# Layer-0 attention: score chunks alternate with half chunks of transposed scores, value products in one block

**Profile.** One profiled execution on the slowest core, in us unless ns is written; L12 is line 12 of the kernel. 1 busy time (PEld: TensorE's weight loads), 2 busy tenths in 40 slices (PEclk: granted clock), 3 DMA queues, 4 the chain that ended last, 5 costly groups with the idle time before them and its releaser, 6 DMA issues. The chain is left out here.

```text
span 3276.8 us, 47767 instructions
## 1 busy us (share of the span) xinstructions
PE 2696.3 (82%) x16994; PEld 1748.3 (53%) x16994; DVE 1857.3 (57%) x5243; ACT 1684.0 (51%) x3718; POOL 727.2 (22%) x732
## 2 busy tenths in 40 slices
PE   5886799999994579999999999999999999983011
PEld 2443334433433446776777777777767776763010
DVE  2321777777761245555555555555555555554997
ACT  2443577777770055555555555555555555541110
POOL 3665021122112411111111111111111111101436
PEclk9988799999997789999999999999999999996555
DMA  2444433333314530000000000000000000001013
GB/s 80 155 134 130 128 116 107 108 109 110 107 50 153 180 110 3 3 3 10 3 11 3 4 9 4 3 11 3 11 3 4 9 3 4 3 4 62 26 40 114
DMA packets 127699, 174.34 MB, mean 53 GB/s; under 512 B 19312, under 2 KB 100592, under 8 KB 127344
## 3 DMA queue, kind: packets, MB, share of 16 engines
q1 hardware_dynamic: 119280, 162.43, 16.1%
q0 software_dynamic: 8192, 8.94, 1.0%
HBM read 115.21 MB, written 56.10 MB: 52 GB/s over the span
## 5 line engine op out<-in xcount | busy, mean ns | idle before, releaser
L732 DVE CUSTOM_DVE_ANT_0 a_masked<-ps,a_behind 128x128 bf16<-128x128 f32 (+3 forms) x1024 | 446.7, 487 | 138.8 <-PE ps L618 137.3
L704 ACT ACTIVATE a_p<-ps 128x1024 f32<-128x1024 f32 (+2 forms) x384 | 337.8, 881 | 150.3 <-PE ps L643 148.6
L1407 DVE TENSOR_TENSOR m_mem<-ps,m_mem 128x516 f32<-128x516 f32 x224 | 155.8, 695 | 392.8 <-PE ps L1153 392.8
L1038 POOL TENSOR_TENSOR m_pr<-m_pr,m_prec 128x512 f32<-128x512 f32 x128 | 133.0, 1039 | 988.0 <-DVE m_prec L1379 988.0
L1290 ACT ACTIVATE m_am<-ps,m_rd 64x128 f32<-64x128 f32 x896 | 251.5, 355 | 108.3 <-DVE m_rd L1396 106.0
L1153 PEld LDWEIGHTS ps<-m_delta,m_kn 128*128 128x128 f32 x1792 | 231.6, 193 | 139.1 <-issue 92.4
L618 PE MATMUL ps<-a_k,a_q 96*128 96x128 bf16 (+3 forms) x1024 | 233.1, 309 | 83.0 <-DVE a_rowmax L732 46.5
L1153 PE MATMUL ps<-m_delta,m_kn 128*128 128x129 f32 x1792 | 246.9, 280 | 24.8 <-DVE m_delta L1402 24.8
L1080 PE MATMUL ps<-m_xT,m_wk 128*128 128x512 f32 x512 | 262.2, 595 | 0.0
L1080 PE MATMUL ps<-m_xT,m_wq 128*128 128x512 f32 x512 | 243.2, 598 | 10.1 <-issue 8.8
L598 POOL DMA_DIRECT2D outs<-a_o x256 | 127.9, 506 | 547.9 <-ACT a_o L691 528.2
(11 more groups left out here) (238 smaller groups left out, 5053.0 us busy)
## 6 DMA issues: line engine op xcount, KB each, us to landing
parts<-p_part SPq DMA_DIRECT2D x192, 128.0 KB
a_q<-parts SPq DMA_DIRECT2D x64, 192.0 KB
a_k<-parts SPq DMA_DIRECT2D x64, 192.0 KB
values<-p_v SPq DMA_DIRECT2D x16, 544.0 KB, 4.7
a_v<-values SPq DMA_DIRECT2D x64, 136.0 KB
outs<-a_o POOLq DMA_DIRECT2D x256, 34.0 KB, 2.2
a_q<-parts SPq DMA_DIRECT2D x64, 128.0 KB
a_k<-parts SPq DMA_DIRECT2D x64, 128.0 KB
```

What stands on the lines that cost most here:

```text
L704: nc.scalar.activation(pt[u % 2][:, h0:h0 + n, START[k]:START[k + 1]], src, ACT.Exp, scale=float(HD) ** -0.5).then_inc(exp_done, 1)
L732: last = nc.vector.tensor_tensor_reduce(masked[:, to:to + wide], ps[:, 4 + at % 2, h * wide:(h + 1) * wide], behind[:, S - wide:S], 1.0, - ...
L1407: nc.vector.tensor_tensor(mem[:, :, :], region(0, WB), mem[:, :, :], ALU.add).then_inc(mem_ready, 1)
```

**Old kernel.**

- median of 3 runs: 3277.49 us (3273.44 to 3283.75)
- time of the profiled execution: 3278.63 us
- its span: 3276.8 us
- PE busy: 2696.3 us (82%)
- DVE busy: 1857.3 us (57%)
- ACT busy: 1684.0 us (51%)
- attention stage, 400 to 600 us: PE, DVE, ACT busy: 185.07, 153.57, 154.04 us of 200
- TensorE clock there: 1.00 of full speed

**Reference program.**

```python
scores = jnp.einsum('bqhd,bkhd->bhqk', q, k) / jnp.sqrt(jnp.float32(HD))
scores = jnp.where(causal[None, None], scores, jnp.float32(-1000000000.0))
probs = jax.nn.softmax(scores, axis=-1)
out = jnp.einsum('bhqk,bkhd->bqhd', probs, v).reshape(b, s, HID)
...
x = x + s * g
```

**Modification.** The order of TensorE's queue within a unit changes, nothing that it computes. Write T for a half of a transposed chunk (what fits one PSUM bank; there are 11), S for a plain score chunk, M for the transposition of the maxima and V for a value block. Before, a unit was T T S S, T T M S S, T T V S S, T T V S S, T T V S S, T V S. Now it is T S five times and once more, with M between the fourth T and its S, then V V V V, and then T S five times. The copy of the maxima on ScalarE stays where it was, behind the third exponential.

```diff
-    S_AT = ((0, 1), (2, 3), (4, 5), (6, 7), (8, 9), (10,))
-    MAX_AT, PV_AT = 1, 2
+    HALVES = tuple((c, i) for c, (k, _, n) in enumerate(E_CHUNKS) for i in range(1 if n * (S - k * P) <= S else 2))
+    MAX_AT, PV_AT = 3, 5
...
-            def turned_score(u, c):
+            def turned_score(u, c, half):
                 slot, (k, h0, n), at = u % NSLOT, E_CHUNKS[c], u * N_E + c
-                if c == 0:
+                if c == 0 and half == 0:
                     pe.wait_ge(m_placed, u + 1)
-                if at >= 2:
+                if at >= 2 and half == 0:
                     pe.wait_ge(exp_done, at - 1)
                 wide = S - k * P
-                each = S // wide
-                for lo in range(0, n, each):
-                    bank, heads = 2 * (at % 2) + lo // each, min(each, n)
...
-                last.then_inc(st_ready, 1)
+                heads = min(S // wide, n)
+                lo, bank = half * heads, 2 * (at % 2) + half
...
+                if lo + heads == n:
+                    last.then_inc(st_ready, 1)
...
-                for c in range(N_E):
-                    turned_score(u, c)
-                    if c == MAX_AT and u + 1 < NU:
+                for i, (c, half) in enumerate(HALVES):
+                    turned_score(u, c, half)
+                    if i == MAX_AT and u + 1 < NU:
                         turn_max(u + 1)
-                    if u and c >= PV_AT:
-                        values(u - 1, c - PV_AT)
                     if u + 2 < NU:
-                        for i in S_AT[c]:
-                            score(u + 2, i)
+                        score(u + 2, i)
+                    if u and i == PV_AT:
+                        for k in range(NBLK):
+                            values(u - 1, k)
...
-                    if c == MAX_AT + 1 and u + 1 < NU:
+                    if c == 2 and u + 1 < NU:
                         copy_max(u + 1)
```

More of the change, by code:

```diff
@@ L627, in turn_max @@
                 last.then_inc(mt_ready, 1)
-            def turned_score(u, c):
+            def turned_score(u, c, half):
                 slot, (k, h0, n), at = u % NSLOT, E_CHUNKS[c], u * N_E + c
-                if c == 0:
+                if c == 0 and half == 0:
                     pe.wait_ge(m_placed, u + 1)
-                if at >= 2:
+                if at >= 2 and half == 0:
                     pe.wait_ge(exp_done, at - 1)
                 wide = S - k * P
-                each = S // wide
-                for lo in range(0, n, each):
-                    bank, heads = 2 * (at % 2) + lo // each, min(each, n)
[L639 to L644, removed]
-                last.then_inc(st_ready, 1)
+                heads = min(S // wide, n)
+                lo, bank = half * heads, 2 * (at % 2) + half
+                for h in range(heads):
+                    nc.tensor.matmul(ps[:, bank, h * wide:(h + 1) * wide], ks[slot][0:STACK + MROWS, h0 + lo + h, k * P:(k + 1) * P],
+                                     qs[slot][0:STACK + MROWS, h0 + lo + h, k * P:S], start=(h == 0), stop=False, skip_group_check=True)
+                diagonal = ps[:, bank, 0:heads * wide].rearrange("p (h c) -> p h c", h=heads)[:, :, 0:P]
+                last = nc.tensor.matmul(diagonal, w["ident_b"][:, :], w["mask_kq"][:, :].unsqueeze(1).broadcast_to([P, heads, P]),
+                                        start=False, stop=True, skip_group_check=True)
+                if lo + heads == n:
+                    last.then_inc(st_ready, 1)
             def values(u, k):
```

**Effect.** The edit hardly moved the run time (+0.18%).

The change made the kernel slightly slower: 3281.22 us (3277.45 to 3285.48, 20 runs) against 3274.57 us (3269.98 to 3283.75, 20 runs) before, a ratio of 1.0018 with a 95% interval of 1.0011 to 1.0025. That is 6.7 us, or about 0.1 us for each of the 64 units.

A forecast was written before the change was run, and what follows sets the result against it. TensorE and VectorE bound each other: 2.6 us of pause and round trips against 2.2 us of idle, less about 0.2 us of tails, makes 0.2 us more per unit, 14 us over 64 units: 3291 us, 8 in 10 between 3270 and 3317.

The forecast's parts named there:

- bare readouts: VectorE readout tails that the old pauses exposed in each attention unit; predicted to fall away, saving about 0.2 us a unit.
- What bounds the stage: Attention stage: TensorE and VectorE hold each other up; VectorE idles 2.2 us a unit, all before score chunks.
- ScalarE isn't in the way: Pause of the value blocks: ScalarE's 1.87 us copy falls under the value blocks, so it adds nothing.
- 2.3 us of idle in the one pause: Four value blocks together: VectorE, with about 0.55 us of work buffered, idles some 2.3 us once a unit.
- the round trip of a bank: Score chunks outside the pause: waiting for a PSUM bank to be read and refilled adds 0.2 to 0.35 us a unit.
- The rival to the forecast: Old round trips stalled TensorE more, value blocks run at column rate: 9.75 us units, 3265 us; over 0.3% faster given 0.17.

**Why the prediction had the right direction, by luck, and too large a step.**

**Main cause.** In the attention stage the unit of work is set by VectorE's row maxima plus the pauses in which TensorE runs value products. The change swapped three pauses of 2.14 us in all for one of 2.38 us and left two bare readouts of 0.08 us out. These nearly cancel, and the unit went from 9.94 to 10.02 us. What makes it longer is a new wait inside the one pause: its first value block must wait for ScalarE's copy out of bank 6, 0.18 us a unit. With that copy moved one exponential earlier the changed kernel's unit is 9.84 us and the kernel 0.9981 times the old one (3269.55 against 3275.72 us); the same move in the old kernel does nothing (0.9997). Without that wait the change makes the kernel faster. Half of the change is worse than none: with the blocks grouped and the pairs kept the unit is 10.14 us, with alternation and the blocks spread 10.13 us, though by the timeline the latter has the same wait in it.

**What bounds the stage: right.** The prediction said that VectorE and TensorE hold each other up and that VectorE's idles are the pauses of the value blocks. With the first value block run twice, VectorE's idle in the pause grew by 0.86 us and the kernel took 1.0178 times the old time. About 0.67 us more TensorE work per unit, put where TensorE waited for VectorE anyway, cost nothing (1.0017, as the change itself), with TensorE busy 190.05 us of 200.

**The first step that failed: "ScalarE isn't in the way", 0 us.** The prediction gave 2.3 us of idle in the one pause; it was 2.38 us, so this number looked right. It took the value blocks for 2.3 to 2.45 us, and they hold TensorE for 2.28 us. But it looked only at ScalarE's 1.87 us copy of the maxima. The other copy, 0.59 us out of bank 6, came to lie just ahead of the block: it ends at 649.83 where the last score chunk ends at 649.87. Its 0.18 us stood in no term; the pause without it is 2.20 us.

**The second step that failed: the round trip of a bank, 0.2 to 0.35 us a unit.** The prediction read 0.62 us from the end of a readout (643.20) to the next use of the bank (643.82) in the kernel before, of which 0.19 us lie between the readout's end and the start of the next score product (643.39). But in the old order a value block stood in TensorE's queue just there, and by this row TensorE ran it until 643.46:

```profile
643.05 0.41 PE L656 MATMUL ps<-a_p,a_v 128*17 128x128 f32 x8
```

The score product started 0.07 us ahead of that end. In the changed kernel the product starts 0.06 us after the readout's end (643.40 to 643.46), the bank is in use again after 0.53 us, and VectorE goes from one 512-wide chunk to the next in 0.61 us with no gap. The steps that stay above what VectorE itself needs (0.48 us from one 384-wide chunk to the next) are 0.03 us on one such chunk and 0.06 us before the first of them, 0.09 us a unit in all. And the kernel before had already paid as much: there that step from 643.12 to 643.82 is 0.70 us, 0.09 us above 0.61. So the term that was put at 0.2 to 0.35 us comes to nothing.

**The sum again.** By the timelines VectorE's idle went from 2.14 us (0.96, 0.60 and 0.58) to 2.38 us, two bare readouts of 0.08 us fell away (0.16 us; the prediction had about 0.2), and the round trips cost 0.09 us before and after. That is 0.24 - 0.16 = 0.08 us a unit, 5 us in all, where the prediction added up 0.2 us a unit and about 14 us (0.2 times 64 is 12.8) and 6.7 us were measured.

**The direction was luck.** The two errors pull opposite ways. With the round trips at what they measure and ScalarE out of the way, as the prediction held it to be, the same sum gives 2.20 - 2.14 - 0.16, or 0.10 us a unit less than before, a faster kernel. So did the run with the copy moved: 0.9981. The changed kernel is slower only through the wait that the prediction ruled out.

**The rival to the forecast** was that the old order's round trips stalled more than counted, for 9.75 us a unit. The mechanism exists, but it is small in the old order: 0.09 us a unit there, and 0.36 us with the blocks grouped and the pairs kept. Against that last kernel alternation is worth much: 10.14 us a unit with pairs, 9.84 us with alternation and the copy early, two kernels in neither of which a block waits for the copy.

What stays open is part of the last 0.09 us: why the first 384-wide chunk after the turning of the maxima comes 0.06 us late was read from the timeline (the product starts at 648.53, behind the turning that starts at 648.21) and not tried.

**What to carry to other kernels.**

When two engines pass buffers back and forth, split the unit into stretches where one of them is never idle and pauses where it is. Work of the other engine was paid in full in the second here, and free in the first where it fitted into a wait of that engine. Judge an order as a whole: here each half of the change by itself made the unit 0.19 to 0.20 us longer, and both together 0.08. When work is gathered into one block, check every wait of its first instruction against its new start, also those that had time to spare before (the copy out of bank 6 ended 0.61 us ahead of the block in the old order); a one-line move of a 0.59 us copy turned 1.0018 into 0.9981. And take a latency only from a place where the engine that is released had nothing left in its queue.

**What the runs showed of the hardware.**

- A wait of TensorE for ScalarE can stand in the profile as issue time. The value block in the changed kernel shows 0.32 us of issue, with the copy early 0.17 us; the 0.15 us between them belong to the wait, and VectorE's pause shrank by 0.18 us.
- From the end of VectorE's readout to the start of TensorE's next product into the bank 0.06 us pass when TensorE is free (643.40 to 643.46 in the changed kernel). From the start of a score product of 384 columns to the start of a VectorE that stands idle for it 0.37 us pass (642.47 to 642.84).
- The 16 value products of a unit (32 records in the trace) hold TensorE for 2.28 us in one block, against 0.98 us for the 4 widest of them (8 records) alone. At the rate of those, 512 of 1,280 columns, they would take 2.45 us.
